# A selective scan whose chunks all start from 0, with the carried state added to the drive, and the softmax moved behind the routing

### What does this kernel compute?

```python
x = layernorm(x + mamba(x))            # x: (8, 2048, 256), float32
x = layernorm(x + moe(x))

def mamba(x):                          # 512 inner channels, 16 states
    u, z = split(x @ W_in)
    uc = silu(causal_depthwise_conv(u, conv_w, conv_b))
    dt_r, Bm, Cm = split(uc @ W_x)
    dt = softplus(dt_r @ W_dt + b_dt)
    A = -exp(A_log)
    h = 0                              # at the start of each of 8 sequences
    for t in range(2048):
        h = exp(dt[t] * A) * h + dt[t] * uc[t] * Bm[t]
        y[t] = sum_n(h * Cm[t])
    return ((y + uc * D_param) * silu(z)) @ W_out

def moe(x):                            # 16384 tokens, 16 experts, capacity 1024
    xn = x / sqrt(mean(x * x) + 1e-5) * norm_weight
    logits = xn @ router_weight.T + router_bias
    probs = softmax(logits)
    idx = top_k(logits.T, 1024)        # each expert picks its tokens
    y = gelu(xn[idx] @ fc1 + fc1_bias) @ fc2 + fc2_bias
    output = scatter_add(y * probs.T[idx]) / (sum of the chosen probs, where > 0)
```

### What does the change do?

Every scan now has 0.0 for its initial value. For a chunk that continues a sequence, `first_exponents` (GpSimd) and `first_decays` (ScalarE) make the decay of the chunk's first column for all 16 states and 4 groups at once; `hand` (VectorE, in two halves) multiplies it with the state, and `join` adds the product to the first column of each step's drive, one step ahead of its scan. The layer norm's scale goes straight into the table's row, and the row's own norm is kept as one more column (`row[:, :, D]`): the logits are multiplied by it, and the experts' phase scales the gathered rows on VectorE (`scale_rows`). The softmax leaves the scan stage: the logits are turned by TensorE in the routing phase, exponentiated and divided once for all tokens, and each token's 16 gates are stored and gathered (`gather_own`). The places of the front work are others as well.

```diff
-PE_AT = dict(x=(0.0, 0.3, 0.3, 0.6), c=1.6, dt=(1.6, 2.0, 2.3, 3.0), under=(1.0, 1.3), y=(2.6, 3.0, 3.6, 4.3),
-             out=(4.3, 5.3, 5.6, 5.6), u=(6.0, 6.0, 6.0, 6.3, 6.6, 7.0, 7.0, 7.3), conv=(7.6, 8.0, 8.3, 8.6, 8.6,
-             9.0, 9.3, 9.6, 10.0, 10.3, 10.6, 10.6, 11.0, 11.0, 11.3, 11.6), xn=(12.0, 12.0), route=12.3,
-             logits=14.6, z=(12.6, 12.6, 13.0, 13.0, 13.3, 13.6, 14.0, 14.3), skip=(14.6, 14.6))
-ACT_AT = dict(sum=(0.6, 1.0), x=1.0, c=1.6, dt=(1.8, 2.3, 2.6, 3.3), exp=(3.0, 3.3, 4.6, 5.6), ln=5.8, halo=0.8,
-              u=(6.3, 6.6, 7.0, 7.6), conv=(9.6, 10.3, 11.3, 11.8), silu=12.6, x1=(6.8, 6.8, 7.3, 9.0), row=(7.6,
-              9.6, 10.6, 11.0), xn=(12.0, 12.3), z=(12.8, 13.3, 13.8, 14.6), skip=(14.6, 14.8), exps=13.8,
-              logits=15.8, probs=15.3)
-DVE_AT = dict(gate=(2.6, 3.3, 4.0, 4.0), add=(5.6, 6.0), norm=6.0, logits=12.6, probs=14.0)
-POOL_AT = dict(dt=(10, 10, 11, 12, 13, 15), root=8)
+PE_AT = dict(x=(0.0, 0.3, 0.3, 0.6), c=3.0, dt=(1.6, 2.0, 2.6, 3.3), under=(1.0, 1.3), y=(2.0, 3.0, 3.6, 3.6),
+             out=(4.3, 4.6, 5.3, 5.6), u=(6.0, 6.0, 6.0, 6.3, 6.6, 6.6, 7.3, 8.6), conv=(7.0, 7.6, 8.0, 8.3, 8.6,
+             9.0, 9.3, 9.6, 9.6, 10.0, 10.3, 11.3, 11.3, 11.6, 12.0, 12.3), xn=(12.3, 12.3), route=12.3,
+             logits=15.6, z=(13.0, 13.3, 13.3, 13.6, 14.0, 14.3, 15.0, 15.3), skip=(14.6, 15.3))
+ACT_AT = dict(first=13.3, sum=(0.3, 0.8), x=1.6, c=3.0, dt=(1.8, 2.3, 2.8, 3.3), exp=(2.8, 3.3, 4.3, 4.6), ln=5.3,
+              halo=0.6, u=(6.3, 6.6, 6.8, 8.6), conv=(8.3, 10.3, 11.3, 12.3), silu=12.8, x1=(9.0, 9.3, 10.0, 11.3),
+              xn=(12.3, 12.6), z=(13.6, 13.8, 14.6, 15.3), skip=(14.8, 15.6), logits=15.6)
+DVE_AT = dict(hand=(14.0, 2.3), gate=(2.6, 3.3, 3.6, 3.6), add=(5.6, 5.6), norm=5.6, logits=13.0)
+POOL_AT = dict(dt=(8, 9, 10, 11, 13, 15), root=9)
...
+            def first_decays(f):
+                first_dt.wait_ge(act, f)
+                act.activation(first_da[:], first_da[:], ACT.Exp).then_inc(first_decay.sem, 1)
...
-                act.activation(xk[:, q, :], xk[:, q, :], ACT.Identity, scale=scales[:, 0, q:q + 1],
+                act.activation(row[:, q, 0:D], xk[:, q, :], ACT.Identity, scale=scales[:, q:q + 1],
                                bias=shift[:, q:q + 1]).then_inc(x1_made.sem, 1)
-
-            def make_row(c, q):
-                x1_made.wait_ge(act, c, q)
-                act.activation(row[:, q, 0:D], xk[:, q, :], ACT.Copy, scale=scales[:, 1, q:q + 1]).then_inc(xn_made.sem, 1)
 
             def copy_xnT(c, k):
                 t_made.wait_ge(act, c, k)
                 act.activation(xnT[:, k, :], front("xn", k), ACT.Copy, scale=nw_col[:, k:k + 1]).then_inc(t_copied.sem, 1)
-
-            def exp_logits(c):
-                sm_ops.wait_ge(act, c, 0)
-                for q in range(Q):
-                    op = act.activation(lg_e[:, q, :], lg[:, q, :], ACT.Exp, bias=lg_max[:, q:q + 1])
-                op.then_inc(ex_made.sem, 1)
-
-            def make_probs(c):
-                sm_ops.wait_ge(act, c, 2)
-                for q in range(Q):
-                    op = act.activation(row[:, q, D:], lg_e[:, q, :], ACT.Copy, scale=lg_r[:, q:q + 1])
-                op.then_inc(probs_made.sem, 1)
...
+                if m == 0 and j:
+                    dve.wait_ge(joined, joins(c, n))
+                if m == 0 and not j:
                     driven.wait_ge(dve, s)
-                    carried.wait_ge(dve, s + -N)
                 decayed.wait_ge(dve, s, m)
-                before = 0.0 if j == 0 else state[:, n, m:m + 1]
                 dve.tensor_tensor_scan(h[:, n % 4, m, :], da_ps[:, m % 2, :], h[:, n % 4, m, :],
-                                       before, ALU.mult, ALU.add).then_inc(scanned.sem, 1)
+                                       0.0, ALU.mult, ALU.add).then_inc(scanned.sem, 1)
+
+            def joins(c, n):
+
+                starts = c.base // SEQ + 1
+                return Count(c.reg, c.per * (SEQ - 1) // SEQ * N, (c.base - starts) * N + n + 1).value()
+
+            def hand(f, half):
+
+                rows = slice(half * N // 2, (half + 1) * N // 2)
+                first_decay.wait_ge(dve, f)
+                carried.wait_ge(dve, step(f + -1, (half + 1) * N // 2 - 1))
+                dve.tensor_tensor(hand_on[:, rows, :], first_da[:, rows, :], state[:, rows, :],
+                                  ALU.mult).then_inc(handed.sem, 1)
+
+            def join(c, n):
+
+                driven.wait_ge(dve, step(c, n))
+                handed.wait_ge(dve, c, 2 * n // N)
...
+                column = h[:, n % 4, :, 0]
+                dve.tensor_tensor(column, column, hand_on[:, n, :], ALU.add).then_inc(joined, 1)
...
-                dve.tensor_tensor(lg, front("route")[:, 0:Q * E].rearrange("p (q e) -> p q e", q=Q),
-                                  rb_row[:].unsqueeze(1).to_broadcast([P, Q, E]), ALU.add).then_inc(l_read.sem, 1)
-                l_read.wait_ge(dve, c)
-                dve.tensor_reduce(lg_max[:], lg, AX.X, ALU.max, negate=True).then_inc(sm_ops.sem, 1)
-
-            def softmax(c):
-                ex_made.wait_ge(dve, c)
-                dve.tensor_reduce(lg_s[:], lg_e[:], AX.X, ALU.add).then_inc(sm_ops.sem, 1)
-                sm_ops.wait_ge(dve, c, 1)
-                dve.reciprocal(lg_r[:], lg_s[:]).then_inc(sm_ops.sem, 1)
+                for q in range(Q):
+                    op = dve.scalar_tensor_tensor(lg[:, q, :], front("route")[:, q * E:(q + 1) * E], row[:, q, D:D + 1],
+                                                  rb_row[:], ALU.mult, ALU.add)
+                op.then_inc(l_read.sem, 1)
...
+                    for half in placed(at, DVE_AT, "hand"):
+                        hand(c if half else c + 1, half)
...
+                    if n + 1 < N and j:
+                        join(c, n + 1)
+                    if n + 1 == N and (j + 1) % SEQ:
+                        join(c + 1, 0)
...
+            def first_exponents(f, slot):
+
+                dt_ops.wait_ge(pool, f, 4)
+                handed.wait_ge(pool, f + -1)
+                pool.tensor_tensor(first_da[:], dt[:, slot, :, 0].unsqueeze(1).to_broadcast([P, N, M]),
+                                   a_neg[:].rearrange("p m n -> p n m"), ALU.mult).then_inc(first_dt.sem, 1)
...
+                    for b in range(NB):
+                        t = pe.transpose(lgt_ps[:, b, :], lg[:, b * P:(b + 1) * P], ident[:])
+                        if b % 4 == 3:
+                            t.then_inc(lgt_made, 1)
...
+                @block.scalar
+                def _(act):
+                    flat = odds[:].rearrange("p b e j -> p b (e j)")
+                    for k in range(NB // 4):
+                        act.wait_ge(lgt_made, k + 1)
+                        act.activation(flat[:, 4 * k:4 * k + 4], lgt_ps[:, 4 * k:4 * k + 4, :],
+                                       ACT.Copy).then_inc(lgt_copied, 1)
...
-                sp.wait_ge(inv_copied, 1)
-                sp.dma_start(d["inv"].rearrange("(b p) o -> b (p o)", p=P)[Q:, :], inv_rows[:]).then_inc(inv_stored, 16)
-                sp.dma_start(d["inv"].rearrange("(b p) o -> b (p o)", p=P)[:Q, :], inv_rows[0:Q, :]).then_inc(inv_stored, 16)
+                sp.wait_ge(share_ops, 5)
+                sp.dma_start(d["gates"][CH:].rearrange("(j b p) e -> p j b e", p=P, b=NB),
+                             shares[:]).then_inc(shares_stored, 16)
+                sp.dma_start(d["gates"][0:CH].rearrange("(q p) e -> p q e", p=P), shares[:, 0, 0:Q]).then_inc(shares_stored, 16)
...
+                act.wait_ge(odds_ops, 2)
+                act.activation(odds[:], odds[:], ACT.Exp).then_inc(odds_ops, 1)
                 copy_turn(first, 0, range(TURNS))
-                act.wait_ge(inv_turned, 1)
-                act.activation(inv_rows[:], inv_ps, ACT.Copy).then_inc(inv_copied, 1)
...
+                def part_logits():
+
+                    by_token = odds[:].rearrange("p b e j -> p b j e")
+                    dve.wait_ge(lgt_copied, NB // 4)
+                    dve.tensor_reduce(lg_top[:], by_token, AX.X, ALU.max).then_inc(odds_ops, 1)
+                    dve.wait_ge(odds_ops, 1)
+                    dve.tensor_tensor(odds[:], odds[:], lg_top[:].unsqueeze(2).to_broadcast([P, NB, E, J]),
+                                      ALU.subtract).then_inc(odds_ops, 1)
...
-                    dve.wait_ge(probs_in, 16)
-                    dve.scalar_tensor_tensor(taken[:], slot_hi[:].rearrange("p b (e j) -> p j b e", e=E), 0.0,
-                                             probs[:].rearrange("p (j b) e -> p j b e", j=J), ALU.is_gt,
-                                             ALU.mult).then_inc(inv_ops, 1)
-                    dve.wait_ge(inv_ops, 1)
-                    dve.tensor_reduce(total[:], taken[:].rearrange("p j b e -> p (j b) e"), AX.X,
-                                      ALU.add).then_inc(inv_ops, 1)
-                    dve.wait_ge(inv_ops, 2)
```

(140 more changed lines are left out.)

### What does the profiler show before the change?

How to read it: one execution, slowest core, us unless ns; L and a number is a source line. 1 busy time by engine, 2 the same in 40 slices (tenths; PEclk the granted TensorE clock), 3 DMA queues, 4 the chain that set the end, 5 groups by cost and what they waited for, 6 DMA issues and landing times. The chain is left out here.

```text
span 5050.4 us, 78864 instructions
## 1 busy us (share of the span) xinstructions
PE 4431.1 (88%) x24734; PEld 2656.0 (53%) x24734; DVE 3935.7 (78%) x4983; ACT 3420.4 (68%) x5548; POOL 3802.7 (75%) x1388
## 2 busy tenths in 40 slices
PE   7999999999999999999999999999961599999990
PEld 3555555555555555555555555555541366666660
DVE  3899999989999998999999989989969434433325
ACT  4888888888888888888888888888850133232225
POOL 2888888888888888888888888888840277776753
PEclk9999999999999999999999999999985799999995
DMA  1111111221111111121111111121120133333327
GB/s 59 52 60 52 52 60 52 64 65 60 52 60 52 60 52 52 64 73 53 53 58 52 61 52 61 62 66 52 60 58 0 55 82 79 70 74 72 72 55 270
DMA packets 148372, 322.41 MB, mean 64 GB/s; under 512 B 36776, under 2 KB 109676, under 8 KB 127132
## 3 DMA queue, kind: packets, MB, share of 16 engines
q1 hardware_dynamic: 114716, 266.34, 16.0%
q0 software_dynamic: 28672, 34.69, 4.1%
q10 hardware_dynamic: 4608, 16.78, 0.8%
HBM read 246.28 MB, written 71.47 MB: 63 GB/s over the span
## 5 line engine op out<-in xcount | busy, mean ns | idle before, releaser
L962 POOL TENSOR_TENSOR sb_h<-sb_dtu,sb_b_row 128x2048 f32<-128x2048 f32 x512 | 2319.6, 4543 | 526.0 <-PE hT_ps L430 439.0
L817 DVE TENSOR_TENSOR_SCAN sb_h<-da_ps,sb_state,sb_h 128x512 f32<-128x512 f32 x1536 | 1896.9, 1267 | 41.8 <-ACT da_ps L650 36.8
L650 ACT ACTIVATE da_ps<-sb_dt,sb_a_neg 128x512 f32<-128x512 f32 x2050 | 1416.3, 692 | 308.8 <-DVE sb_h L817 294.8
L430 PEld LDWEIGHTS hT_ps<-sb_ident,sb_h 128*128 128x128 f32 x8208 | 930.1, 142 | 958.1 <-issue 599.2
L430 PE MATMUL hT_ps<-sb_ident,sb_h 128*128 128x128 f32 x8208 | 1222.8, 281 | 86.8 <-ACT sb_chT L660 36.6
L833 DVE SCALAR_TENSOR_TENSOR sb_yT<-hT_ps,sb_cT,sb_yT 128x512 f32<-128x512 f32 x1026 | 753.6, 734 | 207.8 <-PE hT_ps L430 194.7
L660 ACT ACTIVATE sb_chT<-hT_ps,sb_cT 128x512 f32<-128x512 f32 x1026 | 702.8, 685 | 192.5 <-PE hT_ps L430 185.1
L817 DVE TENSOR_TENSOR_SCAN sb_h<-da_ps,sb_h 128x512 f32<-128x512 f32 x512 | 604.0, 1208 | 54.5 <-ACT da_ps L650 45.5
L440 PE MATMUL sum_ps<-sb_chT,sb_ident 64*64 64x512 f32 x4104 | 588.5, 643 | 62.5 <-ACT sb_chT L660 58.3
L364 PE MATMUL f_ps<-sb_u,sb_conv_d 128*128 128x512 f32 x1088 | 536.3, 593 | 0.0
L1562 POOL DMA_INDIRECT rows_x<-sb_give,sb_idx x128 | 414.8, 3240 | 71.0 <-issue 41.6
(11 more groups left out here) (172 smaller groups left out, 5301.4 us busy)
## 6 DMA issues: line engine op xcount, KB each, us to landing
sb_b_row<-b_rows SPq DMA_DIRECT2D x130, 1024.0 KB, 4.7
sb_w<-in_W SPq DMA_DIRECT2D x32, 1024.0 KB, 7.0
rows_table<-sb_row SPq DMA_DIRECT2D x33, 544.0 KB
sb_xT<-in_xT SPq DMA_DIRECT2D x34, 512.0 KB, 4.4
sb_xk<-in_x SPq DMA_DIRECT2D x33, 512.0 KB, 4.3
rows_x<-sb_xk SPq DMA_DIRECT2D x33, 512.0 KB
sb_x_f<-rows_x SPq DMA_DIRECT2D x32, 512.0 KB, 4.9
out<-sb_out_f ACTq DMA_DIRECT2D x32, 512.0 KB, 5.0
```

Of the source, the lines that this page charges most:

```text
L430: t = pe.transpose(hT_ps[:, 0 if q in ON_ACT else 1, m * P:(m + 1) * P], h[:, slot, m, q * P:(q + 1) * P], ident[:])
L650: act.activation(da_ps[:, m % 2, :], dt[:, slot, m, :], ACT.Exp, scale=a_neg[:, m, n:n + 1]).then_inc(decayed.sem, 1)
L817: dve.tensor_tensor_scan(h[:, n % 4, m, :], da_ps[:, m % 2, :], h[:, n % 4, m, :], before, ALU.mult, ALU.add).then_inc(scanned.sem, 1)
L962: pool.tensor_tensor(h[:, n % 4], dtu[:, slot], b_row[:, n // GN % 2, n % GN, :].unsqueeze(1).to_broadcast([P, M, CH]), ALU.mult).then_inc ...
```

### How fast was the old version?

| | us |
|---|---|
| median of 3 runs (lowest to highest) | 5056.04 (5038.15 to 5057.52) |
| the profiled execution's own time | 5052.23 |
| its span in the profile | 5050.4 |
| TensorE busy, of the span | 4431.1 (88%) |
| VectorE busy | 3935.7 (78%) |
| ScalarE busy | 3420.4 (68%) |
| GpSimd busy | 3802.7 (75%) |
| mean granted clock | 0.948 |

### What happened to the run time?

Run time went up by 6.0%.

The changed kernel takes 5349.48 us (5337.11 to 5358.99), against 5048.51 us for the kernel before on the same chip: a ratio of 1.060, with a 95% interval of 1.057 to 1.063. It is 6% slower.

The account below looks back on a forecast made before the run. VectorE and TensorE were taken to bound the scan stage, TensorE alone the experts. Sum: 5056 - 22 (scans) + 14 (joins) - 45 (softmax) = 5003, forecast 5005 us, range 4930 to 5065.

Parts of the forecast that it names:

- What bounds the stage: Scan stage: VectorE and TensorE set the pace together, busy 105.2 and 104.4 us in a chunk of 112.8 us.
- The price of the join: Scan stage: 16 joins a chunk at the carry's 147 ns, at most 2.4 us, 0.6 exposed; 14 us added.
- How much of it shows: Scan stage: a quarter of VectorE's time shows, as a starting chunk with 3.5 us less takes 112.0, not 112.8 us.
- Shorter scans: Scan stage, 24 continuing chunks: scans from 0 take 1208, not 1267 ns; 0.9 of 3.8 us a chunk, 22 us saved.
- The late softmax and the freed ScalarE: Scan stage, all 32 chunks: about 4.4 us less ScalarE work a chunk, a third exposed, 1.4 us; 45 us saved.
- The experts: Start of the experts' stretch: row scaling on VectorE, which has room beside TensorE, changes 0 to 5 us either way.
- The way to the other side: Scan stage: joins need GpSimd's drive earlier, 2.5 us new waits in 24 chunks, no ScalarE return: 5110 us; chance of slower 0.13.

### Why was the prediction wrong?

The cause of the slowdown is the small addition that hands the state on (the join, 128x4, 384 times). Both its sources lie in SBUF, and VectorE held it back until GpSimd's instruction under way had ended, in 153 of the 384 uses, 356.5 us together. With nothing changed but one source moved to PSUM, the kernel took 5072.5 us in place of 5349.5 us, the joins 144 ns on average in place of 1015 ns. And an addition of two scratch tiles in SBUF, put 384 times into the kernel before, made that slower by 388 us, with nothing else of the change.

- **What bounds the stage: right.** The prediction said that VectorE and TensorE set the pace of the scan stage. Since VectorE's queue runs in order, each wait of the join stands ahead of the scan that TensorE turns next; TensorE's wait for scans between 1000 and 3500 us rose from 13.3 to 149.3 us, and with the join's source moved to PSUM it was 17.1 us.
- **The price of the join: wrong, the step that failed.** The prediction took for the join the 147 ns of `carry`, which keeps the state at a chunk's end and writes as few columns, and a quarter of that as exposed: 14 us in all. The carry has a single source, and in 512 uses, 508 of them inside a GpSimd instruction, it never took over 158 ns. The join has two, both in SBUF, and takes 132 ns at best, 1015 ns on average and 4416 ns at worst. GpSimd is busy about 97 us in each chunk, mostly with instructions of 4.5 us, so a join often meets one. The size of an instruction was compared, and not where its sources lie. Against the 14 us, handing the state on cost 370.6 us: that much less time the kernel took with the joins and all that feeds them left out. The wait is 277 us of it. `hand`, which multiplies the state with the first column's decay (64 instructions, 34.1 us of VectorE), and the making of that decay had no term in the sum.
- **How much of it shows: wrong as well.** VectorE's added time was put at a quarter of its length, from a single pair of chunks. The 277 us that moving the source gave back are 83% of the 335 us by which the joins' busy time fell (389.9 to 55.2 us). Of the 419 us that the scratch additions took in the kernel before, 388 us reached the end. Short savings on each scan arrived at under a half. Why long waits show more isn't shown; two things go with them: TensorE's single waits for a scan reached 5.0 us, where the longest had been 0.7 us, and TensorE's own busy time in the scan stage rose from 3452.2 to 3591.2 us, at a mean granted clock of 0.95 in place of 0.97. With one source of the join in PSUM it was 3501.6 us, at 0.97.
- **Shorter scans: right in kind, too small.** A scan that starts from 0 takes 1208 ns and not 1267 ns, as forecast; the gain was put at 22 us, a quarter of the 91 us that VectorE saves, and measured at 39.5 us, by taking only the state out of the scan in a kernel without joins.
- **The late softmax and the freed ScalarE: right in kind, and near in size by luck.** Forecast was 45 us for the kernel, a third of 4.4 us of ScalarE in each of 32 chunks. With the state back in the scan and the rest of the change kept, the stage ended 44.4 us earlier and the kernel 30 us. But ScalarE's busy time in the scan stage fell from 3072.7 to 2989.7 us, 2.6 us a chunk and not 4.4, so over half of it showed and not a third, or the new places of the front work gave the rest: softmax and places weren't tried apart.
- **The experts: over the forecast.** Expected were 0 to 5 us at their start, either way. In the changed kernel the experts' stretch took 10.6 us more, and 11.6 us more with the state back in the scan. TensorE, which before was busy 869.8 of 870 us there, now waits about a microsecond for each expert until VectorE has scaled the gathered rows. TensorE's waits in that stretch of the changed kernel:

```profile
PE turn_ps L1362 <- DVE sb_rows L1527: 16.0, 15, 1.6
```

- **The way to the other side: not the one that was named.** The prediction's slower case had the join wait for the next step's drive, on GpSimd. GpSimd was the engine indeed, but a scratch addition that depends on no drive waits just as long (4493 ns at worst): it was the instruction under way that counted, and not the data. The 5110 us of that case were also some 240 us short of the 5349.5 us measured.

The account, in medians: 5048.6 us before; late softmax and places -30; scans from 0 -39.5, which gives 4978.9; the handing on with one source of the join in PSUM +93.6, which gives 5072.5; the wait of the joins +277, which gives 5349.5. What the 93.6 us consist of wasn't tried apart. On VectorE there are 55.2 us of the joins themselves, 45.3 us of `hand` (64 products of 128x32, also of two SBUF sources, 29 of them held back), and 37.5 us in which VectorE was idle before a join, in this one run mostly for the decay that it reads from PSUM. That is 138 us, so not all of it reached the end.

The Trainium skill's page "SBUF — State Buffer", section "Who interferes with whom", says that a VectorE instruction with two SBUF inputs takes its second input through the read interface that GpSimd uses. The traces agree: with two SBUF sources 153 joins waited out GpSimd, with one of them in PSUM none of 384 did (235 began inside a GpSimd instruction), and the single-source carry never did. The same page's section "SBUF: two separate sides" adds that whichever starts first keeps the interface for its whole instruction; the join that began 2.02 us into a drive of 4.53 us and ended 0.02 us behind it fits.

### What carries over to other kernels?

Before a small VectorE instruction is added beside a busy GpSimd, look at where its sources lie, not only at its size: with two in SBUF it may cost the rest of GpSimd's instruction (here up to 4.5 us for 4 columns), with one in PSUM or a single source it costs its own 0.15 us. When a group's mean is far over that of its like, ask the trace for the minimum, median and maximum, and lay the long ones beside the other engines' timelines: a common end names the cause. And a saving on each instruction and a wait between them do not weigh the same: of 59 ns off each scan under a half arrived, of the 335 us by which the joins became shorter five sixths did. With these waits went a lower granted clock of TensorE (0.95 in place of 0.97 over the scan stage), so look at TensorE's busy time for the same matmuls too.

### What did the runs show of the hardware?

- The wait isn't shown as idle time or as waiting for an engine: it is part of the instruction's own duration (a join of 4416 ns, with 0.0 us of idle before the joins). In this case a list of waits says nothing of it.
- It was not only the drive that held the join back: behind the sums and products that make dt, 128x2048 with two SBUF sources on GpSimd, it waited in the same way (72 of the 153). `hand` was held back as well (161 ns at best, 4366 ns at worst with the join out of the way).
- Scans, with one source in PSUM and one in SBUF, kept their 1209 ns in the changed kernel beside a GpSimd as busy as before. In the kernel before, a scan that also read its initial value from SBUF, one value for each partition, took 1285 ns at most in 1536 uses, 1384 of them begun inside a GpSimd instruction; so this further operand didn't bring the wait:

```profile
L817 DVE TENSOR_TENSOR_SCAN sb_h<-da_ps,sb_state,sb_h x1536: 1249/1271/1285, 216.5 to 3727.7; 128x512 f32<-128x512 f32 x192
```
